# Linear attention: another order of TensorE's step, with the other engines' orders to match

### What is the reference?

```
q, k, v = xn @ Wq.T, xn @ Wk.T, xn @ Wv.T          # xn: layer norm of x; 16 heads of 32, chunks of 128 tokens
phi_q, phi_k = elu(q) + 1, elu(k) + 1
A   = tril(phi_q @ phi_k.T)                        # per head and chunk
num = A @ v + phi_q @ S_prev                       # S_prev: sum of phi_k.T @ v over the chunks before
den = A.sum(-1) + phi_q @ Z_prev + EPS             # Z_prev: sum of phi_k over the chunks before
x   = x + (num / den) @ Wp.T + bp
```

### What does the change do?

The PE's step had four groups of projections, each followed by plain fp32 work: scores, **out**, transposes of phi_q, **q**, transposes of phi_k, **k**, numerators and key-values and transposes of y, **v**. Now it has two: both phi transposes and the scores, **q, k**, numerators and key-values and transposes of y, **v, out**. The output projection of a tile stands in the step that transposes its y (lag 5 in place of 6). The wait for v goes from the scores to the numerators, and the rings' lists and the orders of ACT, DVE and POOL follow.

```diff
-        LX, LQ, LF, LC, LY, LW = 1, 2, 3, 4, 5, 6
+        LX, LQ, LF, LC, LO, LW = 1, 2, 3, 4, 5, 6
...
         proj = Ring(proj_banks, sem("a_proj_full"), [
-            ("out", LW, x_out_done, 1, 1), ("q", LQ, pos_done, 2, 1), ("k", LQ, pos_done, 2, 2), ("v", LQ, v_done, 1, 1)])
+            ("q", LQ, pos_done, 2, 1), ("k", LQ, pos_done, 2, 2), ("v", LQ, v_done, 1, 1), ("out", LO, x_out_done, 1, 1)])
...
@@ ScalarE: phi_qt copy ahead of xt_hi; phi_parts of q behind the phi_kt copy @@
             def step(s):
+                t = s - LF
...
                 t = s - LX
...
-                t = s - LF
...
-                t = s - LQ
-                if t.exists():
-                    phi_parts(t, 0, "q")
                 t = s - LF
...
                 t = s - LQ
                 if t.exists():
+                    phi_parts(t, 0, "q")
                     phi_parts(t, 1, "k")
...
@@ VectorE: x_out first; masks ahead of xt_lo; phi_k's sum last @@
             def step(s):
+                t = s - LW
+                if t.exists():
+                    dve.wait_ge(proj.full, proj.filled(t, "out"))
...
                 t = s
...
+                t = s - LC
+                if t.exists():
+                    for h in range(HG):
+                        mask_heads(t, h)
                 t = s - LX
...
-                t = s - LC
-                if t.exists():
-                    for h in range(HG):
-                        mask_heads(t, h)
-                t = s - LW
...
                 for j in range(2):
                     running_sum(s - LC, j)
-                t = s - LY
+                t = s - LO
...
+                t = s - LQ
+                if t.exists():
+                    if t.after(2):
+                        dve.wait_ge(kv_full, t.count(2, -2))
+                    phi_sum(t, 1, phi_k[:, t.pair])
...
@@ TensorE @@
             def step(s):
+                t = s - LF
+                if t.exists():
+                    pe.wait_ge(phi_done, t.count(2, 2))
+                    transposes(t, "phi_q", phi_q[:, t.pair])
+                    transposes(t, "phi_k", phi_k[:, t.pair])
                 t = s - LC
                 if t.exists():
                     pe.wait_ge(phi_kt_done, t.count(1, 1))
                     pe.wait_ge(phi_qt_done, t.count(1, 1))
-                    pe.wait_ge(v_done, t.count(1, 1))
                     scores(t)
-                t = s - LW
-                if t.exists():
-                    pe.wait_ge(yt_lo_done, t.count(1, 1))
-                    project(t, "out", yt_hi, yt_lo, 3)
-                t = s - LF
-                if t.exists():
-                    pe.wait_ge(phi_done, t.count(2, 2))
-                    transposes(t, "phi_q", phi_q[:, t.pair])
                 t = s - LQ
                 if t.exists():
                     pe.wait_ge(xt_lo_done, t.count(1, 1))
                     project(t, "q", xt_hi, xt_lo, 0)
-                t = s - LF
-                if t.exists():
-                    transposes(t, "phi_k", phi_k[:, t.pair])
-                t = s - LQ
-                if t.exists():
                     project(t, "k", xt_hi, xt_lo, 1)
                 t = s - LC
                 if t.exists():
+                    pe.wait_ge(v_done, t.count(1, 1))
                     for j in range(2):
                         numerators(t, j)
                     for j in range(2):
                         key_values(t, j)
-                t = s - LY
+                t = s - LO
                 if t.exists():
                     pe.wait_ge(y_done, t.count(2, 2))
                     transposes(t, "yt", y[:, t.pair])
                 t = s - LQ
                 if t.exists():
                     project(t, "v", xt_hi, xt_lo, 2)
+                t = s - LO
+                if t.exists():
+                    pe.wait_ge(yt_lo_done, t.count(1, 1))
+                    project(t, "out", yt_hi, yt_lo, 3)
```

More of the change, by code:

```diff
@@ L268, in linear_attention_phase @@
             ("phi_q", LF, phi_qt_done, 1, 1),
-            ("phi_k", LF, phi_kt_done, 1, 1), ("yt", LY, yt_lo_done, 1, 1)])
+            ("phi_k", LF, phi_kt_done, 1, 1), ("yt", LO, yt_lo_done, 1, 1)])
         proj = Ring(proj_banks, sem("a_proj_full"), [
-            ("out", LW, x_out_done, 1, 1), ("q", LQ, pos_done, 2, 1), ("k", LQ, pos_done, 2, 2), ("v", LQ, v_done, 1, 1)])
+            ("q", LQ, pos_done, 2, 1), ("k", LQ, pos_done, 2, 2), ("v", LQ, v_done, 1, 1), ("out", LO, x_out_done, 1, 1)])
         att_full, num_full, kv_full = sem("a_att_full"), sem("a_num_full"), sem("a_kv_full")
@@ L385, in step @@
             def step(s):
+                t = s - LF
+                if t.exists():
+                    act.wait_ge(tr.full, tr.filled(t, "phi_q"))
+                    if t.after(2):
+                        act.wait_ge(num_full, t.count(2, -2))
+                    act.activation(phi_qt[:, t.pair], tr.bank(t, "phi_q")[:].rearrange("p (g c) -> p g c", g=GROUPS), ACT.Copy).then_inc(phi_qt_done, 1)
                 t = s - LX
@@ L478, in step @@
             def step(s):
+                t = s - LW
+                if t.exists():
+                    dve.wait_ge(proj.full, proj.filled(t, "out"))
+                    dve.wait_ge(x_bias_done, t.count(1, 1))
+                    if t.after(2):
+                        dve.wait_ge(stored[t.pair], t.halves(16))
+                    dve.tensor_tensor(x_out[:, t.pair], proj.bank(t, "out")[:], x_bias[:, t.pair], ALU.add).then_inc(x_out_done, 1)
                 t = s
@@ L510, in step @@
                     quotient(s - LC, j)
+                for j in range(2):
+                    running_sum(s - LC, j)
+                t = s - LO
+                if t.exists():
+                    dve.wait_ge(yt_hi_done, t.count(1, 1))
+                    dve.tensor_tensor(yt_lo[:, t.pair], tr.bank(t, "yt")[:].rearrange("p (k c) -> p k c", k=KT),
+                                      yt_hi[:, t.pair].bitcast(F32), ALU.subtract).then_inc(yt_lo_done, 1)
                 t = s - LQ
@@ L515, in step @@
                     phi_sum(t, 1, phi_k[:, t.pair])
-                for j in range(2):
-                    running_sum(s - LC, j)
-                t = s - LY
-                if t.exists():
-                    dve.wait_ge(yt_hi_done, t.count(1, 1))
-                    dve.tensor_tensor(yt_lo[:, t.pair], tr.bank(t, "yt")[:].rearrange("p (k c) -> p k c", k=KT),
-                                      yt_hi[:, t.pair].bitcast(F32), ALU.subtract).then_inc(yt_lo_done, 1)
             steps(dve, step, NTILES, LW)
```

### What did one profiled run look like?

How to read it: one execution, slowest core, us unless ns; L and a number is a source line. 1 busy time by engine, 2 the same in 40 slices (tenths; PEclk the granted TensorE clock), 3 DMA queues, 4 the chain that set the end, 5 groups by cost and what they waited for, 6 DMA issues and landing times. The chain is left out here.

```text
span 2779.0 us, 78948 instructions
## 1 busy us (share of the span) xinstructions
PE 2662.1 (96%) x29078; PEld 2201.2 (79%) x29078; DVE 1671.3 (60%) x3536; ACT 1454.8 (52%) x3827; POOL 1365.0 (49%) x1728
## 2 busy tenths in 40 slices
PE   7996999999999999998599999999999999999997
PEld 6785778888888888886478888888888888888885
DVE  4533444455544554454567777777777777777765
ACT  3333333443334333432476667666676666767672
POOL 3342222222222222222467777777777777777764
PEclk9998999999999999999699999999999999999998
DMA  4433212211121112211211110111111111111100
GB/s 143 126 105 114 67 61 68 68 60 60 64 72 60 60 60 71 64 53 58 84 31 61 50 48 34 51 57 48 48 34 60 48 48 48 37 56 48 48 24 31
DMA packets 88076, 169.00 MB, mean 61 GB/s; under 512 B 17680, under 2 KB 17680, under 8 KB 87472
## 3 DMA queue, kind: packets, MB, share of 16 engines
q1 hardware_dynamic: 87984, 167.76, 18.7%
HBM read 118.25 MB, written 49.48 MB: 60 GB/s over the span
## 5 line engine op out<-in xcount | busy, mean ns | idle before, releaser
L1273 ACT ACTIVATE stage<-b_heads,b_shift,b_q_inv 128x121 f32<-128x121 f32 x1024 | 450.8, 465 | 60.0 <-DVE b_shift L1453 60.0
L353 POOL TENSOR_TENSOR a_kv_prev<-a_kv_sum,a_own_head 128x264 f32<-128x264 f32 x128 | 87.9, 707 | 712.8 <-DVE a_kv_sum L470 527.4
L1154 POOL TENSOR_TENSOR stage<-stage,b_inv 128x484 f32<-128x484 f32 x256 | 267.3, 1054 | 275.8 <-DVE b_inv L1462 275.8
L1286 ACT ACTIVATE b_pt<-b_tr 121x512 f32<-121x512 f32 x256 | 139.5, 599 | 194.2 <-PE b_tr L1501 194.2
L189 PE MATMUL b_proj<-b_wq_hi,b_xt_hi 128*128 128x512 f32 x512 | 216.0, 422 | 12.6 <-DVE b_xt_lo L1436 12.6
L1273 ACT ACTIVATION_READ_ACCUMULATOR stage<-b_heads,b_shift,b_q_inv 128x1 f32 x1024 | 223.2, 218 | 0.0
L1172 POOL TENSOR_TENSOR b_q_inv<-b_q_sum,b_half 128x16 f32<-128x16 f32 x64 | 213.5, 3335 | 0.0
L189 PE MATMUL b_proj<-b_wo_hi,b_ot_hi 128*128 128x512 f32 x512 | 212.7, 415 | 0.0
L476 DVE TENSOR_TENSOR a_phi_q<-a_pos,a_expo 128x512 f32<-128x512 f32 x64 | 44.3, 692 | 269.2 <-ACT a_expo L383 269.2
L1448 DVE TENSOR_REDUCE b_top<-b_heads 128x4 f32<-128x484 f32 x256 | 168.6, 658 | 61.4 <-PE b_heads L1520 61.4
L189 PE MATMUL b_proj<-b_wq_lo,b_xt_hi 128*128 128x512 f32 x512 | 204.0, 398 | 0.0
(11 more groups left out here) (202 smaller groups left out, 7715.5 us busy)
## 6 DMA issues: line engine op xcount, KB each, us to landing
a_x_t<-in_x_cols SPq DMA_DIRECT2D x64, 256.0 KB, 2.7
a_x_in<-in_x SPq DMA_DIRECT2D x64, 256.0 KB, 2.9
a_x_res<-in_x SPq DMA_DIRECT2D x64, 256.0 KB, 2.6
x_scratch<-a_x_out SPq DMA_DIRECT2D x64, 256.0 KB, 2.0
b_x_in<-x_scratch SPq DMA_DIRECT2D x64, 256.0 KB, 2.7
b_x_res<-x_scratch SPq DMA_DIRECT2D x64, 256.0 KB, 2.9
out<-b_y_out SPq DMA_DIRECT2D x64, 256.0 KB, 2.1
keys_scratch<-c_kt SPq DMA_DIRECT2D x16, 488.0 KB, 6.2
```

Source lines behind the costliest of these rows:

```text
L353: pool.tensor_tensor(kv_prev[:, 2 * j:2 * j + 2].rearrange("p g (h c) -> p g h c", h=HG), kv_sum[:, j].unsqueeze(2).broadcast_to([P, 2, HG ...
L1154: pool.tensor_tensor(prob[:, t.pair, slots, 0:KEYS], prob[:, t.pair, slots, 0:KEYS], inv[:, t.pair, slots].unsqueeze(2).broadcast_to([P, 4 ...
L1273: act.activation(prob[:, t.pair, n, 0:KEYS], heads.bank(t, f"sim{g}")[:, (n - 4 * g) * KPAD:(n - 4 * g) * KPAD + KEYS], ACT.Exp, bias=shif ...
L1286: act.activation(pt[0:KEYS, 4 * j:4 * j + 4], tr.bank(t, f"pt{j}")[0:KEYS, :].rearrange("p (h c) -> p h c", h=4), ACT.Copy).then_inc(pt_do ...
```

### How fast was the old version?

| | |
|---|---|
| time, median of 3 runs | 2778.02 us (2777.6 to 2780.12) |
| the profiled execution | 2780.74 us, its span 2779.0 us |
| PE / DVE / ACT / POOL busy, whole span | 96% / 60% / 52% / 49% |
| linear attention, 600 to 900 us: PE / DVE / ACT / POOL busy | 300.00 / 148.50 / 118.50 / 69.61 us |
| PE busy, 1200 to 1300 and 1300 to 1400 us (the phase's end and the next one's start) | 98.95 and 52.21 us |
| granted clock of TensorE, 600 to 1200 us | 1.00 |

### Did it help?

Change in run time: +0.21%.

| | before | after |
|---|---|---|
| time, median of 20 runs | 2777.48 us (2774.06 to 2780.12) | 2783.2 us (2780.95 to 2787.51) |
| ratio, 95% interval | | 1.0021 [1.0015, 1.0027] |
| span of the profiled execution | 2779.0 us | 2785.8 us |
| PE busy over the span | 2662.1 us | 2664.2 us |

The change costs 5.7 us, 0.21%. TensorE does the same work; in the profiled executions its busy time grew by 2.1 us of the 6.8 us by which the span grew, so most of the loss is waiting. These two executions took 2780.74 and 2787.51 us, 3.3 and 4.3 us above the medians, so what their rows add up to need not close on 5.7 us.

The account below looks back on a forecast made before the run. The prediction took TensorE, busy all 300 us of a stretch in the middle of the linear attention, as the bound. Its sum was 2778 - 2 (steady step) + 5 (drain) = 2781 us, range 2768 to 2789 us.

Parts of the forecast that it names:

- the steady step: In each linear attention step, joining transposes and scores gives back perhaps 0.03 us, 64 x 0.03 = 2 us.
- The drain's price: In the last steps, waits for masks (2 x 2.5 us) and yt_lo (2 x 1.4 us); 5 of 7.8 us counted.
- The rival for a faster end: Four of eight projection/plain-fp32 changes go: 64 x 0.4 = 26 us, less 5, 2757 us; faster by over 0.2% given 0.23.
- No new wait in the steady step: In the steady step, masks end far ahead of the numerators and yt_lo has the value projection (2.8 us) to finish in.

### Why was the prediction right in its main term, left out the clock and failed on the steady step?

**The main cause.** The change makes the kernel 5.7 us slower because TensorE, in the last steps of the linear attention, waits for VectorE's causal masks: two waits of 2.60 us, each followed by numerators at a lower clock. In the old order the output projection of an older tile (12 matmuls, 2.8 us) stood between scores and numerators in every step; in the new one the query and key projections do, and they don't exist once the last tile has been projected. With the drain of the change (its last steps, in which the pipeline empties) alone put into the kernel before, that kernel took 2782.62 us, 5.3 us more; with the masks of the last two tiles left out of the changed kernel, it took 2777.26 us, as before the change.

**How much the forecast is worth.** 2781 us was forecast and 2783.2 us measured. The range of 21 us is nearly four times the loss and would have held no change at all as well. The most likely outcome named, a change within 0.2%, was missed by a hair: the loss is 0.21%, and slower by over 0.2% had been given 0.27.

**The drain's price was named, and the clock left out of it.** The prediction found the masks' waits (2 x 2.5 us) and the later output projections' waits for yt_lo (2 x 1.4 us), and then counted 5 of these 7.8 us, since other waits were there before. In the profiles the stretch from the value projection of the last tile to its output projection grew by 33.83 - 26.06 = 7.8 us. Its parts: 2 x 2.60 us for the masks, one more wait of 1.41 us for yt_lo (three where there were two: the kernel before waits so for its last two tiles, not for the last alone as the prediction had it), less 0.46 + 0.59 us of pauses that went, plus 3.83 + 3.27 - 2 x 2.48 = 2.1 us of slower numerators; 7.7 us together. So the waits alone add 5.6 us, near the 5 us forecast, and the fall of the clock was put at nothing. The sum closes in part by chance: the transposes of y behind the second slow group, at the lower clock too, put the projection behind them off by 0.47 us more (2.53 us in place of 2.06 us from the one to the other), so some 0.4 us that no row here names went the other way. The changed kernel's profiled execution was the slowest of its 20; in the kernel before with the new drain the same stretch grew by 31.63 - 26.06 = 5.6 us, nearer to what the medians show.

**The clock.** It was granted at 0.54 in the first numerators behind a wait of 2.60 us and at 0.70 in the next, a mix of the two levels, and at 1.00 in the same matmuls of the kernel before, which come without a wait. The Trainium skill says in "TensorE: Matmul & The Clock Gate", section "What's actually happening", that the array's clock is gated between 1.2 and 2.4 GHz by how busy the array has been of late; these rows agree, as it fell where TensorE had stood still.

**The steady step gave nothing back.** This is the step that failed. The prediction took 0.03 us a step, 2 us in all, for joining the transposes to the scores, as one weight load would overlap differently; no row showed such a gain. Over 43 steps the new order took 707.02 to 707.16 us in three kernels and the old one 706.65 us in two: 0.01 us a step more, not 0.03 us less. Joined, the two transposes and the scores cost 2.17 us, and apart 2.16 us. Over 64 steps it is 0.6 us lost in place of 2 us won. With the 5.3 us that the new drain alone cost the kernel before, that makes 5.9 us, near the 5.7 us measured, so this term is about the distance to the 3 us that the prediction's sum added. It is not a full account: behind the linear attention the profiles with the new order are 0.6 to 1.4 us longer too, and nothing explains that.

**The rival for a faster end.** It said that each change between projections and plain fp32 work costs 0.10 us, and that four of eight go. The gap goes with something else. In the new order the scores follow plain fp32 transposes, and they start 710.67 - 710.14 = 0.53 us behind the start of the transposes of phi_k, which themselves start 0.43 us behind those of phi_q: the 0.10 us is there between two groups of plain fp32, while transposes that follow a projection start at its ordinary interval, 0.23 to 0.24 us. The scores use quarter tiles of the array, the transposes and the projections all of it. The Trainium skill, "TensorEngine Tiling (Array Packing)", section "Key Properties", says that a change of tiling mode drains the engine; the trace agrees, with 0.10 us for one entry, though no run changed the tiling alone. The number of such changes is the same in both orders, four a step, so there was nothing to win.

**No new wait in the steady step.** The prediction saw none, and this held: TensorE is busy for all 300 us of 600 to 900 us in both kernels.

**What stays open.** With the old drain put back, the changed kernel took 2779.27 us, 2 us above before with an interval that holds zero; its profile shows a pause of 1.26 us amid numerators that no row explains. How the loss divides between the masks' waits and the clock behind them was not separated by a run. The stretch ahead of the 43 steps varies by some 5 us between executions of the same order, with the lengths of pauses that the profile ties to nothing and with the clock behind one of them (below), so no share of the loss can be read there.

### What carries over to other kernels?

An order that hides a latency behind the work of a newer tile has no cover once tiles run out; an order that hides it behind the work of an older tile still has. When a software pipeline is reordered, walk through the last steps with the missing projections struck out, and give the drain an order of its own if it waits. Before grouping matmuls by type, read from the distance between starts which change costs anything: here the gap went with the tiling mode, whose changes the grouping kept.

### What was not expected of the hardware?

A single wait of TensorE of 2.60 us was followed by a granted clock of 0.54 over the next 3 us, and a second one by 0.70; in the kernel before with the new drain one of 2.56 us was followed by 0.59. So a wait can cost half as much again as it lasts: 1.35 us of slower matmuls behind 2.60 us of standing still (3.83 - 2.48).

The length of the wait alone doesn't tell whether the clock falls. Behind a wait of 1.53 us in that kernel, and behind the changed kernel's first wait of 1.41 us (1296 to 1299 us), it stayed at 1.00, but early in the linear attention a shorter pause cost the clock and a longer one didn't, in both kernels. Lines of TensorE's timeline before the change, and then after it:

```profile
337.71 0.27 PE L534 MATMUL a_tr<-a_ident,a_y 128*128 128x128 f32 x1 [1.96 <-issue]
...
408.50 0.60 PE L534 MATMUL a_tr<-a_ident,a_y 128*128 128x128 f32 x4 [2.20 <-issue]
```

```profile
404.15 0.60 PE L534 MATMUL a_tr<-a_ident,a_y 128*128 128x128 f32 x4 [2.26 <-issue]
...
422.14 0.19 PE L572 MATMUL a_attb<-a_v_own,a_att 128*32 128x33 f32 x1 [1.81 <-issue]
```

Behind 1.96 us the clock was 0.57 (338 to 342 us) and behind 1.81 us also 0.57 (423 to 427 us); behind 2.20 and 2.26 us it was 1.00 over the next 3 us.
